# A context split in two parts and a weight load two steps later in the prologue of an attention and expert block

## The chip, the cores and the metric

The kernel runs on one core of one Trainium2 chip, in one launch. The metric is the device time of an execution in microseconds; three executions are given before the change. The profile is of one further execution.

## The reference

The input is x, 16 sequences of 64 tokens of width 256 (1024 tokens in all), and a context of the same shape. A gated attention block comes first: two kinds of attention, one over the tokens themselves (q, k, v) and one over the context (qx, kx, vx), each with 16 query heads over 8 key heads of width 128, with norms over each head, and with inputs rounded to an 8-bit grid. Both results go through one output projection. Then a mixture of 16 experts, of which each token takes two, beside a shared one.

```python
ln_out = _ln(_layernorm(x), ln_w, ln_b)
q  = _ln(linear_fp8(ln_out, wq));  k = _ln(linear_fp8(ln_out, wk));  v = linear_fp8(ln_out, wv)
core = gqa(q, k, v)
qx = _ln(linear_fp8(ln_out, wqx)); kx, vx = split(ctx @ w_kv_x.T); kx = _ln(kx)
xout = gqa(qx, kx, vx)
x = x + tanh(g_xattn) * (fp8(concat([core, xout]) / smooth) @ wproj.T) * scale
x = x + tanh(g_ffn) * experts(_layernorm(x))
```

## The kernel before

The 1024 tokens are 8 tiles of 128. Each tile is worked in four steps c = 0 to 3, so the attention has 32 steps n = 4t + c. A step projects four banks of 512 columns (BANKS, in the list's order): in c = 0 and 1 k, q, q, v; in c = 2 and 3 kx, qx, qx, vx of the context. Each engine has its own program with a function step(t, c), and in each the work of several steps is interleaved: step n projects for n, transposes heads of n-1, does the scores and the softmax of n-2, and the values of n-3; the output projection of n-4 follows (output, L1020). The order in each engine is written out by hand, and semaphores tie the engines together. run_steps writes out tile 0 (n = 0 to 3) and tile 7, and loops over the tiles between.

Tile 0 is the prologue. In it the weights, loaded in bf16, are also folded (fold, L905: centred by a matrix product, scaled, split into a high and a low f16 part by ScalarE, VectorE and POOL), always one step ahead of the projection that reads them.

A context projection (project, L953) multiplies the high part of the context by both parts of the weights and the low part by the high one. ctx_st is the context as loaded, f32, 2 x 1024 columns per partition, in reg2; ctxh and ctxl are its f16 parts. POOL makes them in context_halves (L509 a cast, L511 a subtraction), in its step 0; TensorE waits for ctx_ready ahead of the context banks of tile 0.

POOL runs in order. Its steps, as far as they matter: inputs_big (L524) in c = 2, normalise (L561, the softmax's division), variance (L535, L537), coefficients (L543 to L549, behind ScalarE's roots, L715 and L717), norm_bank twice (L555), then in step 0 context_halves, in c = 0 inputs_over_scale (L491, the scaled inputs of the next tile), in c = 2 inputs_grid (L529), and in step 0 load_output_weights (L486), which loads wp, 2 MB in SBUF, for the output projection. Its landing raises ld_wp. Two engines wait for that: TensorE at the end of its step 3,

```python
                if isinstance(n, int) and n == NU - 1:
                    pe.wait_ge(ld_wp, 16)
```

(L1113, L1114; NU is 4), and SyncE before it fills the scratch table zbuf (L443 to L446), which the experts' scatter needs near the end.

Of the kernel before, what the change touches and what calls it, by code (L numbers as in the profile page):

```python
# [29 lines left out]
ALU = mybir.AluOpType  # L30
# [3 lines left out]
P = 128  # L34
NB, S, H = 16, 64, 256
TOK = NB * S
NT = TOK // P
HC = H // P
# [48 lines left out]
def ge(eng, sem, value):  # L87

    if isinstance(value, int) and value <= 0:
        return  # L90
    eng.wait_ge(sem, value)


def live(n, back):

    return not isinstance(n, int) or 0 <= n - back < 4 * NT
# [21 lines left out]
def build(nc, x, cols, rowc, ident, cen, tri, slot, ctxT, wkvN, wqN, wkN, wvN, wqxN, wpT, rwT, wffn, out):  # L118
    ctx = ExitStack()
    with ctx:  # L120
# [6 lines left out]
        def sem(name):  # L127
            return ctx.enter_context(nc.semaphore(name))
# [32 lines left out]
        ctxh = arena[:, 32768:34816].rearrange("p (c t) -> p c t", c=HC)  # L161
        ctxl = arena[:, 34816:36864].rearrange("p (c t) -> p c t", c=HC)
# [17 lines left out]
        ctx_st = reg2[:, :]  # L180
# [109 lines left out]
        def low_on(engine, j):  # L290

            return len([i for i in range(j + 1) if (i in BY_POOL) == (engine == "pool")])
# [57 lines left out]
        ctx_hi = sem("ctx_hi")  # L350
        ctx_ready = sem("ctx_ready")
# [126 lines left out]
        def _(gp):  # L478
# [4 lines left out]
            def load_output_weights():  # L483

                gp.wait_ge(ld_wkv, 16)
                gp.dma_start(wp[:, :, :], wpT.rearrange("(h p) o -> p h o", p=P)).then_inc(ld_wp, 16)  # L486

            def inputs_over_scale(T):
                gp.wait_ge(xT_evac, 4)
                ge(gp, xgrid_done, T)  # L490
                gp.tensor_tensor(xin[:, :].rearrange("p (j c t) -> p j c t", j=4, c=HC),  # L491
                                 xT[:, :, bass.ds(T * P, P)].unsqueeze(1).to_broadcast([P, 4, HC, P]),
                                 sinv[:, :].rearrange("p (j c) -> p j c", j=4).unsqueeze(3)
                                 .to_broadcast([P, 4, HC, P]), ALU.mult).then_inc(xin_done, 1)
# [7 lines left out]

            gp.wait_ge(prep_done, 1)

            def context_halves():

                gp.wait_ge(ld_ctx, 16)
                high = ctxh[:, :, :].rearrange("p c t -> p (c t)")
                gp.tensor_copy(high, ctx_st).then_inc(ctx_hi, 1)  # L509
                gp.wait_ge(ctx_hi, 1)  # L510
                gp.tensor_tensor(ctxl[:, :, :].rearrange("p c t -> p (c t)"), ctx_st, high, ALU.subtract)\  # L511
                  .then_inc(ctx_ready, 1)

            def chained(sem, ins, count):

# [5 lines left out]
            def inputs_big(T):  # L521

                gp.wait_ge(xmag_done, T + 1)
                gp.tensor_tensor(xin16, xin[:, :], xm[:, :], ALU.add).then_inc(xbig_done, 1)  # L524

            def inputs_grid(T):

                gp.wait_ge(xbig_done, T + 1)
                gp.tensor_tensor(xq[:, bass.ds(T * XW, XW)], xin16, xm[:, :], ALU.subtract).then_inc(xgrid_done, 1)  # L529

            def variance(n, x):

                gp.wait_ge(bn_done, n + 1)
                ge(gp, coef_done, n)
                gp.tensor_tensor(va[:, :], st[:, :, 2], epsc[:, x, :], ALU.add).then_inc(var_done, 1)  # L535
                gp.wait_ge(var_done, n + 1)
                gp.tensor_tensor(vw[:, :], va[:, :], newt[:, 0, :], ALU.mult).then_inc(achain, 1)  # L537

            def coefficients(n):

                gp.wait_ge(achain, n + 1)
                gp.wait_ge(root_done, n + 1)
                chained(nchain, gp.tensor_tensor(nw[:, 0, :], vw[:, :], r0[:, :], ALU.mult), 3 * n + 1)  # L543
                chained(nchain, gp.tensor_tensor(nw[:, 1, :], nw[:, 0, :], r0[:, :], ALU.mult), 3 * n + 2)
                chained(nchain, gp.tensor_tensor(nw[:, 0, :], nw[:, 1, :], newt[:, 1, :], ALU.add), 3 * n + 3)
                ge(gp, norm0_done, n)
                ge(gp, norm1_done, n)
                ge(gp, norm2_done, n)
                gp.tensor_tensor(cw[:, :], nw[:, 0, :], r0[:, :], ALU.mult).then_inc(coef_done, 1)  # L549

            def norm_bank(n, c, i):

                r = raw[c % 2][i].rearrange("p (h d) -> p h d", d=D)
                gp.wait_ge(coef_done, n + 1)
                gp.tensor_tensor(r, r, cw[:, 4 * i:4 * i + 4].unsqueeze(2).to_broadcast([P, 4, D]), ALU.mult)\  # L555
                  .then_inc((norm0_done, norm1_done, norm2_done)[i], 1)

            def normalise(w, s):
                gp.wait_ge(rinv_done, w + 1)
                ge(gp, probT_done, w - 1)  # L560
                gp.tensor_tensor(probn[s].rearrange("p (g t) -> p g t", t=S),  # L561
                                 prob[s].rearrange("p (g t) -> p g t", t=S),
                                 rinv[:, s, :].unsqueeze(2).to_broadcast([P, 8, S]),
                                 ALU.mult).then_inc(probn_done, 1)

            def step(t, c):
                n = NU * t + c
                proj, attend = live(n, 0), live(n, 2)
                if c == 2 and live(n, -NU):
                    inputs_big(t + 1)  # L570
                if attend:
                    normalise(n - 2, c % 2)
                if proj:
                    variance(n, c // 2)
                    coefficients(n)
                    norm_bank(n, c, 1)
                    norm_bank(n, c, 2)
                if isinstance(n, int) and n == 0:
                    context_halves()
                if c == 0 and live(n, -NU):  # L580
                    inputs_over_scale(t + 1)
                if c == 2 and live(n, -NU):
                    inputs_grid(t + 1)
                if isinstance(n, int) and n == 0:
                    load_output_weights()

            def twin_rows(t0, t1):
# [14 lines left out]

            last = NU * NT
            run_steps(gp, step)
            twin_rows(0, 6)
            normalise(last - 2, 0)
# [283 lines left out]
        def _(pe):  # L890
# [41 lines left out]
            def project(t, c, i):  # L932
                kind, b = BANKS[4 * c + i]
                n = NU * t + c
                if i == 1:
                    ge(pe, v_full, n)
                else:
                    ge(pe, proj_evac, 3 * n + (0, 0, 1, 2)[i])
                ps = proj_ps[i % 2][:, :]
                first = isinstance(t, int) and t == 0  # L940
                if first:
                    j = FOLDS.index((kind, b, 1))
                    pe.wait_ge(fold_lo, low_on("dve", j))
                    ge(pe, fold_pool, low_on("pool", j))
                k = 0
                if kind in ("kx", "vx"):
                    if first:
                        pe.wait_ge(ctx_ready, 1)
                    o = (G * D if kind == "vx" else 0) + 512 * b
                    for a, w in ((ctxh, wkvh), (ctxh, wkvl), (ctxl, wkvh)):  # L950
                        for ch in range(HC):
                            lhs = a[:, ch, bass.ds(t * P, P)]
                            mm = pe.matmul(ps, lhs, w[:, ch, o:o + 512], start=(k == 0), stop=(k == 5))  # L953
                            k += 1
                else:
                    j = XORDER.index(kind)
                    pe.wait_ge(xgrid_done, t + 1)
                    for ch in range(HC):
                        lhs = xq[:, bass.ds(t * XW + (j * HC + ch) * P, P)]
                        for w in (whi, wlo):  # L960
                            mm = pe.matmul(ps, lhs, w[kind][:, ch, 512 * b:512 * b + 512],  # L961
                                           start=(k == 0), stop=(k == 3))
                            k += 1
                mm.then_inc(proj_done, 1)
# [107 lines left out]
            def step(t, c):  # L1072
                n, before = NU * t + c, (c - 1) % NU
                proj, heads, attend = live(n, 0), live(n, 1), live(n, 2)
                if proj:
                    project(t, c, 0)
# [10 lines left out]
                if proj:  # L1087
                    project(t, c, 1)
# [6 lines left out]
                if proj:  # L1095
                    project(t, c, 2)
# [610 lines left out]
```

## Time and profile before

| | us |
|---|---|
| median of three executions | 460.78 |
| lowest and highest | 459.07, 462.51 |
| profiled execution, its own time | 462.56 |
| its span in the trace | 460.8 |

The span is from the first to the last instruction of the profiled execution. The engines are TensorE (PE, with its weight loads as PEld), VectorE (DVE), ScalarE (ACT), GpSimd (POOL) and SyncE (SP). Times in the rows are microseconds from the start of the span unless marked ns. A row of a timeline names the tiles that an instruction writes and reads; in square brackets stands how long the engine was idle before it and what ended that. The clock is the share of TensorE's full clock that was granted.

### The profile page before, as it was taken

How to read it: one execution, taken by the hardware profiler on the slowest of the kernel's cores; microseconds unless marked ns; L12 is line 12 of the kernel's file. 1: busy time of each engine (PE TensorE's matmuls, PEld its weight loads, DVE VectorE, ACT ScalarE, POOL GpSimd, SP SyncE). 2: the span in 40 equal slices, each digit the busy share in tenths (PEclk: the TensorE clock that was granted, in tenths of full speed). 3: DMA queues.
4: the chain of work that ended last, by engine and by line, in shares of the span. 5: the costliest groups of instructions: out<-in, count | busy, mean ns of one | idle time of the engine just before them, and what ended most of it. 6: DMA issues, size and time to landing. Idle time of an engine off the chain costs nothing.

```text
span 460.8 us, 10282 instructions
## 1 busy us (share of the span) xinstructions
PE 407.7 (88%) x3126; PEld 314.1 (68%) x3126; DVE 362.4 (79%) x820; ACT 295.0 (64%) x621; POOL 286.7 (62%) x412
## 2 busy tenths in 40 slices
PE   0477899999999999999999999999998497999970
PEld 0345567777777777777777777777687396999960
DVE  4767979998898999999989899999998851323346
ACT  2488787767767777777776777776983213566620
POOL 2068856885687676688578767765564742367750
PEclk9989999999999999999999999999999778999995
DMA  8940947999950000000000000000086213344308
GB/s 210 271 181 2 121 65 242 260 282 281 256 159 0 0 0 0 0 0 0 0 0 0 0 0 0 0 1 1 1 339 279 87 62 111 113 126 138 104 15 260
DMA packets 34812, 45.68 MB, mean 99 GB/s; under 512 B 3034, under 2 KB 32223, under 8 KB 33888
## 3 DMA queue, kind: packets, MB, share of 16 engines
q1 hardware_dynamic: 26512, 35.48, 25.9%
q0 software_dynamic: 6992, 9.46, 9.3%
q10 hardware_dynamic: 1280, 0.41, 0.4%
q8 instruction: 14, 0.23, 0.2%
q14 instruction: 14, 0.11, 0.1%
HBM read 28.34 MB, written 24.32 MB: 114 GB/s over the span
## 4 chain that ended last, share of the span: by engine, by line
PE 74%; DVE 10%; DMA 5%; ACT 3%; POOL 3%; issue 3%; SPq 0%; POOLq 0%; ACTq 0%; DVEq 0%
PE proj_ps L961 16%; PE score_ps L988 12%; PE proj_ps L953 8%; PE pv_ps L1010 7%; PE out_ps L1020 6%; PE headT_ps L979 6%; PE proj_ps L1126 4%; PE headT_ps L1126 3%; PE score_ps L979 3%; PE probT_ps L996 3%; DMA cenf<-in_cen 2%; PE pv_ps L1141 2%; PE score_ps L1141 1%; DMA wp_sb<-ybuf 1%; DVE arena L1314 1%
## 5 line engine op out<-in xcount | busy, mean ns | idle before, releaser
L961 PE MATMUL proj_ps<-arena 128*128 128x512 f16 x384 | 99.0, 380 | 3.0 <-DVE arena L1359 3.0
L1367 DVE BATCH_NORM_STATS2 st<-rot 128x6 f32<-128x256 f32 x192 | 72.8, 421 | 14.3 <-ACT rot L703 13.3
L703 ACT ACTIVATE rot<-proj_ps 128x512 f32<-128x512 f32 x96 | 56.4, 587 | 20.8 <-PE proj_ps L961 19.1
L555 POOL TENSOR_TENSOR rot<-rot,cw 128x512 f32<-128x512 f32 x64 | 67.7, 1079 | 2.5
L988 PE MATMUL score_ps<-kT,qT 128*128 128x64 f32 x512 | 62.4, 275 | 0.7 <-ACT qT L738 0.5
L988 PEld LDWEIGHTS score_ps<-kT,qT 128*128 128x128 f32 x512 | 59.6, 192 | 3.5 <-ACT qT L738 2.7
L724 ACT ACTIVATE rot<-rot,cw 128x128 f32<-128x128 f32 x128 | 40.9, 391 | 30.8 <-POOL cw L549 30.8
L961 PEld LDWEIGHTS proj_ps<-arena 128*128 (+1 forms) x384 | 37.6, 102 | 27.0 <-issue 3.2
L561 POOL TENSOR_TENSOR reg<-reg,rinv 128x512 f32<-128x512 f32 x32 | 33.4, 1045 | 31.5 <-DVE rinv L1387 31.5
L953 PE MATMUL proj_ps<-arena 128*128 128x512 f16 x192 | 46.7, 379 | 0.6 <-POOL arena L511 0.6
L633 POOL DMA_INDIRECT ybuf<-arena,bslot x32 | 31.5, 983 | 19.8 <-issue 13.4
L543 POOL TENSOR_TENSOR nw<-vw,r 128x12 f32<-128x12 f32 x32 | 10.4, 324 | 48.6 <-ACT r L717 48.6
L1010 PEld LDWEIGHTS pv_ps<-reg,vv 64*128 64x128 f32 x512 | 31.1, 187 | 12.7 <-issue 12.0
L1394 DVE TENSOR_TENSOR yv<-pv_ps,smi 128x512 bf16<-128x512 f32 x62 | 39.4, 677 | 0.0
L979 PE MATMUL headT_ps<-idf,rot 128*128 128x128 f32 x256 | 38.6, 273 | 0.4 <-ACT kT L738 0.4
L1020 PE MATMUL out_ps<-wp_sb,reg 128*128 128x256 bf16 x256 | 34.0, 276 | 4.3 <-DVE reg L1337 3.5
L1010 PE MATMUL pv_ps<-reg,vv 64*128 64x128 f32 x512 | 37.2, 285 | 0.0
L979 PEld LDWEIGHTS headT_ps<-idf,rot 128*128 128x128 f32 x256 | 30.4, 141 | 6.5 <-issue 0.6
L743 ACT ACTIVATE reg<-reg 128x512 f32<-128x512 f32 x32 | 20.1, 627 | 20.5 <-DVE reg L1378 20.5
L1020 PEld LDWEIGHTS out_ps<-wp_sb,reg 128*128 128x128 bf16 x256 | 22.7, 98 | 10.6 <-DVE reg L1337 3.9
L953 PEld LDWEIGHTS proj_ps<-arena 128*128 (+1 forms) x192 | 18.7, 98 | 16.2 <-issue 0.8
L738 ACT ACTIVATE qT<-headT_ps,colv 128x512 f32<-128x512 f32 x32 | 24.9, 780 | 0.8 <-PE headT_ps L979 0.8
(228 smaller groups left out, 872.7 us busy)
## 6 DMA issues: line engine op xcount, KB each, us to landing
zbuf<-fill SPq DMA_DIRECT2D x1, 16576.5 KB, 65.0
arena<-in_wffn SPq DMA_DIRECT2D x4, 1536.0 KB, 13.5
arena<-zbuf SPq DMA_DIRECT2D x31, 128.5 KB, 2.1
wkv_stage<-in_wkvN SPq DMA_DIRECT2D x1, 2048.0 KB, 15.1
wp_sb<-in_wpT POOLq DMA_DIRECT2D x1, 2048.0 KB, 15.6
wp_sb<-ybuf SPq DMA_DIRECT2D x8, 256.0 KB, 4.8
xs<-in_x SPq DMA_DIRECT2D x2, 512.0 KB, 5.2
vv<-in_wqN POOLq DMA_DIRECT2D x1, 1024.0 KB, 12.4
```

What stands on the lines that cost most here:

```text
L555: gp.tensor_tensor(r, r, cw[:, 4 * i:4 * i + 4].unsqueeze(2).to_broadcast([P, 4, D]), ALU.mult)\
L561: gp.tensor_tensor(probn[s].rearrange("p (g t) -> p g t", t=S), prob[s].rearrange("p (g t) -> p g t", t=S), rinv[:, s, :].unsqueeze(2).to_ ...
L703: act.activation(raw[c % 2][i], proj_ps[i % 2][:, :], ACT.Copy).then_inc(proj_evac, 1)
L724: ins = act.activation(r, r, ACT.Copy, scale=cw[:, h:h + 1])
L953: mm = pe.matmul(ps, lhs, w[:, ch, o:o + 512], start=(k == 0), stop=(k == 5))
L961: mm = pe.matmul(ps, lhs, w[kind][:, ch, 512 * b:512 * b + 512], start=(k == 0), stop=(k == 3))
L979: mm = pe.transpose(dst, raw[c % 2][i][:, h * D:(h + 1) * D], idf[:, :])
L988: mm = pe.matmul(score_ps[:, (2 * g + b) * S:(2 * g + b + 1) * S], qT[:, s, 2 * g + b, :], kT[:, s, g, b * S:(b + 1) * S], start=True, sto ...
L1010: mm = pe.matmul(pv_ps[b][:, g * P:(g + 1) * P], vv[rows, u, g * D:(g + 1) * D], pT[rows, g * P:(g + 1) * P], start=True, stop=True)
L1020: mm = pe.matmul(out_ps[:, 0:H], catq[u % 2][:, h * P:(h + 1) * P], wp[:, 8 * u + h, :], start=(u == 0 and h == 0), stop=(u == NU - 1 and ...
L1367: ins = ve.bn_stats(st[:, 4 * i + h:4 * i + h + 2, :].rearrange("p h s -> p (h s)"), raw[c % 2][i][:, h * D:(h + 2) * D].rearrange("p (h d ...
L1394: ins = ve.tensor_tensor(y3[:, :, b * S:(b + 1) * S], pv_ps[b][:, :].rearrange("p (h t) -> p h t", t=S), smi[:, 8 * u:8 * u + 8].unsqueeze ...
```

## The change

context_halves takes a range of tiles. In POOL's step 0 it splits the columns of tile 0 only (256 of 2048 per partition); a second call in step 1, behind that step's norms, splits the columns of tiles 1 to 7. Each call raises ctx_ready by one. TensorE waits for ctx_ready of 1 in tile 0, and of 2 ahead of each context bank of tiles 1 to 7, where there was no such wait. The load of the output weights moves from the end of POOL's step 0 to the end of its step 2. TensorE's and SyncE's waits for ld_wp stay where they are.

```diff
@@ -502,14 +502,14 @@
 
             gp.wait_ge(prep_done, 1)
 
-            def context_halves():
-
+            def context_halves(part, t0, t1):
+
+                high, low, full = [c[:, :, t0 * P:t1 * P] for c in
+                                   (ctxh, ctxl, ctx_st.rearrange("p (c t) -> p c t", c=HC))]
                 gp.wait_ge(ld_ctx, 16)
-                high = ctxh[:, :, :].rearrange("p c t -> p (c t)")
-                gp.tensor_copy(high, ctx_st).then_inc(ctx_hi, 1)
-                gp.wait_ge(ctx_hi, 1)
-                gp.tensor_tensor(ctxl[:, :, :].rearrange("p c t -> p (c t)"), ctx_st, high, ALU.subtract)\
-                  .then_inc(ctx_ready, 1)
+                gp.tensor_copy(high, full).then_inc(ctx_hi, 1)
+                gp.wait_ge(ctx_hi, part + 1)
+                gp.tensor_tensor(low, full, high, ALU.subtract).then_inc(ctx_ready, 1)
 
             def chained(sem, ins, count):
 
@@ -576,12 +576,14 @@
                     norm_bank(n, c, 1)
                     norm_bank(n, c, 2)
                 if isinstance(n, int) and n == 0:
-                    context_halves()
+                    context_halves(0, 0, 1)
+                if isinstance(n, int) and n == 1:
+                    context_halves(1, 1, NT)
                 if c == 0 and live(n, -NU):
                     inputs_over_scale(t + 1)
                 if c == 2 and live(n, -NU):
                     inputs_grid(t + 1)
-                if isinstance(n, int) and n == 0:
+                if isinstance(n, int) and n == 2:
                     load_output_weights()
 
             def twin_rows(t0, t1):
@@ -944,8 +946,7 @@
                     ge(pe, fold_pool, low_on("pool", j))
                 k = 0
                 if kind in ("kx", "vx"):
-                    if first:
-                        pe.wait_ge(ctx_ready, 1)
+                    pe.wait_ge(ctx_ready, 1 if first else 2)
                     o = (G * D if kind == "vx" else 0) + 512 * b
                     for a, w in ((ctxh, wkvh), (ctxh, wkvl), (ctxl, wkvh)):
                         for ch in range(HC):
```

## Rows read from the trace of the kernel before

**Rows 1.** The page's first line: span and instructions.

```profile
span 460.8 us, 10282 instructions
```

**Rows 2.** Windows: length, busy of each engine, granted clock, DMA share, GB/s.

```profile
60.00:320.00 260.00, 259.43 (x2017) 191.45 (x2018) 238.75 (x503) 189.81 (x416) 184.41 (x267) 1.00 0.26 67
```

**Rows 3.** Timeline of TensorE, prologue: start, duration, line, operation, idle before, releaser.

```profile
45.28 1.45 PE L953 MATMUL proj_ps<-arena 128*128 128x512 f16 x6 [0.56 <-POOL arena L511]
...
47.59 2.05 PE L905 MATMUL pv_ps<-cenf,wkv_stage 128*128 128x128 f32 x16 [0.86 <-DVE arena L1314]
...
59.44 0.60 PE L996 MATMUL probT_ps<-idf,reg 128*128 128x128 f32 x4
...
67.85 1.03 PE L961 MATMUL proj_ps<-arena 128*128 128x512 f16 x4
```

**Rows 4.** Timeline of POOL, 0 to 70 us, same columns.

```profile
3.08 0.58 POOL L481 DMA_DIRECT2D arena<-in_wqxN  x1
...
39.08 1.89 POOL L509 CAST arena<-reg 128x2048 f16<-128x2048 f32 x1
41.05 4.08 POOL L511 TENSOR_TENSOR arena<-reg,arena 128x2048 f16<-128x2048 f32 x1
45.09 1.89 POOL L491 TENSOR_TENSOR xin<-xT,sinv 128x1024 bf16<-128x1024 f32 x1
46.93 1.77 POOL L486 DMA_DIRECT2D wp_sb<-in_wpT  x1
48.72 0.26 POOL L535 TENSOR_TENSOR va<-st,epsc 128x12 f32<-128x12 f32 x1
...
50.86 2.04 POOL L555 TENSOR_TENSOR rot<-rot,cw 128x512 f32<-128x512 f32 x2
52.86 2.12 POOL L524 TENSOR_TENSOR xin<-xin,xm 128x1024 f16<-128x1024 bf16 x1
56.15 1.04 POOL L561 TENSOR_TENSOR reg<-reg,rinv 128x512 f32<-128x512 f32 x1 [1.17 <-DVE rinv L1387]
...
64.08 2.13 POOL L529 TENSOR_TENSOR arena<-xin,xm 128x1024 f16<-128x1024 f16 x1
```

**Rows 5.** Groups of POOL by form: busy time, mean ns, idle before.

```profile
L501 POOL TENSOR_TENSOR arena<-reg,arena 128x512 f16<-128x512 f32 x4 | 4.6, 1154 | 0.3
...
L499 POOL CAST arena<-reg 128x512 f16<-128x512 f32 x4 | 2.4, 609 | 23.4 <-ACT reg L679 23.4
```

**Rows 6.** Timeline of ScalarE, 46 to 50 us, columns as in TensorE's.

```profile
46.16 0.77 ACT L738 ACTIVATE qT<-headT_ps,colv 128x512 f32<-128x512 f32 x1
...
49.01 0.21 ACT L715 ACTIVATE vl<-va 128x12 f32<-128x12 f32 x1 [2.08 <-POOL va L535]
```

**Rows 7.** Windows as in Rows 2; last, landing of the output weights' load.

```profile
26.00:27.00 1.00, 0.33 (x6) 0.16 (x3) 0.51 (x1) 1.00 (x3) 0.00 (x0) 1.00 1.17 493
...
49.00:50.00 1.00, 1.00 (x12) 1.00 (x11) 0.82 (x3) 0.95 (x4) 0.71 (x3) 1.00 0.27 26
...
57.00:58.00 1.00, 1.00 (x9) 0.87 (x8) 1.00 (x2) 0.62 (x3) 0.57 (x3) 1.00 1.46 200
...
61.00:62.00 1.00, 1.00 (x12) 1.00 (x11) 0.70 (x2) 0.75 (x2) 0.77 (x4) 1.00 0.48 65
...
DMA to landing us min/median/max: 15.6/15.6/15.6
```

**Rows 8.** TensorE resuming: timeline; windows with PE busy, clock, share, GB/s.

```profile
368.13 0.69 PE L1038 MATMUL out_ps<-idf,arena 128*128 128x128 f32 x2 [3.38 <-DVE arena L1486]
...
368.00:369.00 1.00, 0.87 (x3) 0.50 0.37 132
...
373.00:374.00 1.00, 1.00 (x7) 0.56 0.37 132
...
387.00:388.00 1.00, 0.63 (x4) 0.77 0.81 244
...
390.00:391.00 1.00, 1.00 (x7) 0.53 0.07 23
```

## The prediction

> **What bounds the kernel now.** I read the page first for the span [rows 1], then the windows: from 60 to 320 us TensorE is busy 259.43 of 260 us, while no other engine passes 239 [rows 2]. In that stretch a delay of TensorE has no slack to vanish in: whatever moves the start of the steady stretch moves the end of the kernel by as much. So the question is when TensorE leaves the prologue (steps 0 to 3, the first tile) and starts step 4. In its timeline that is the k projection at 67.85 [rows 3]. Two rows of the prologue show TensorE late: 0.56 us before the first context projection, waiting for POOL's subtraction, and 0.86 us before the fold that follows [rows 3]. On POOL's timeline the reader should see one unbroken run from 39.08 to 52.86: split of the context, scaled inputs of the next tile, load of the output weights, then at last the variance of step 1 [rows 4]. ScalarE is done with its last head at 46.16 + 0.77 = 46.93 and starts the logarithm of step 1 only at 49.01, right after POOL's variance [rows 4, 6]. POOL is what is late there, by some 2 us.
>
> The last thing to read is what lies ahead of 67.85 unseen: at the end of its step 3 TensorE waits for ld_wp (L1114). The load was issued by POOL at 46.93 [rows 4] and landed 15.6 us later, at 62.5 [rows 7]. The wait is met 5.3 us early, and so leaves no row.
>
> **Part 1, the split.** Before: cast 41.05 - 39.08 = 1.97 and subtraction 45.09 - 41.05 = 4.04, together 6.0 us for 2048 columns [rows 4]. The first tile has 256 columns. A line through the 512-column casts and subtractions (609 and 1154 ns) [rows 5] and these 2048-column ones (1.89 and 4.08) [rows 4] gives 0.40 and 0.66, about 1.1 us with the gap between them. So ctx_ready reaches 1 at 40.2 instead of 45.1, and POOL is 4.9 us earlier. The first context projection could start 0.56 us earlier, the fold after it up to 0.86 more. The other 1792 columns cost 1.76 + 3.55 = 5.3 us by the same lines, now behind the norms of step 1. Nothing is saved in total; the work moves by a step.
>
> **Part 2, POOL's new order.** The scaled inputs (1.9) end at 42.1 and the variance of step 1 waits for nobody by the time ScalarE is free at 46.93. From the logarithm's start to the norms' start was 50.86 - 49.01 = 1.85 us [rows 4, 6], the norms take 2.0: they end at 46.93 + 1.85 + 2.0 = 50.8 instead of 52.86. Then POOL's own work is what paces it: rest of the context to 56.1, inputs_big 2.1 to 58.2, normalise 1.0 to 59.2, variance to end of norms 52.86 - 48.72 = 4.14 to 63.3, inputs_grid 2.1 to 65.4 [rows 4]. What waits behind the 5.3 us is the normalise of the first softmax (56.15 before, 58.2 after); its reader, TensorE's probability transposes at 59.44 [rows 3], could have come 1.9 us earlier and now starts at about 59.2. So of a gain of 2 us only 0.2 to 0.8 us is left on TensorE by step 3.
>
> **Part 3, the load of the output weights.** It moves from the end of POOL's step 0 to the end of step 2, so from 46.93 to 65.4. It had 67.85 - 46.93 = 20.9 us ahead of its reader and took 15.6; it now has about 2. Its length in the new place is the disputed term. The windows of one us show its bytes from the one of 49 to 50 to the one of 61 to 62, in the middle at about 200 GB/s with a summed share of 1.46 of the 16 engines [rows 7]: the engines were full with it alone, so a quieter moment would not make it faster. Its issue held POOL for 1.77 us, against 0.58 for the fourth weight load at the start [rows 4]; if that is 0.58 again the landing comes 1.2 us sooner. Bounds: 65.4 + 15.6 = 81.0 and 79.8; I take the middle, 80.4, as neither of the two rows is nearer (VectorE is neither idle there nor in the operations it had at 47). The Trainium skill (SBUF — State Buffer, section "SBUF: two separate sides") says that a load issued by GpSimd can be held up in writing its descriptors while VectorE runs a two-port operation; by it the upper end, 81.0 or a little more, would be the likelier one, and the 1.77 us agrees with it without proving it.
>
> TensorE therefore stands at L1114 from about 67 to 80.4. What is queued behind the wait is everything of step 4; the other engines finish step 3 and then stand too. SyncE's fill of zbuf waits for ld_wp as well (L443) and starts some 9 us later; its reader is the scatter at the end of the kernel, over 200 us away, so it costs nothing. Step 4 starts 80.4 - 67.85 = 12.55 us later (bounds 11.95 and 13.15), and that contains the gains of parts 1 and 2, which only lengthen the wait.
>
> **Part 4, the clock behind the stall.** After shorter idle times of TensorE the granted clock falls to 0.50, the lower of its two levels (1.2 of 2.4 GHz): around the resumption at 387 it was at half for 0.46 + 1 + 1 + 0.94 = 3.4 us (the two windows between the rows are at 0.50), and after 368.1, where it had already fallen before the work resumed, until 373.9, for 5.75 us [rows 8]. At half speed that costs 1.7 and 2.9 us. The step 4 work is gapless like both; after 13 us of idle the clock will have fallen already, as in the second row, though that had longer gaps ahead of it. I take 2.3, with 0 as the floor (no fall) and 2.9 as the upper end.
>
> **Part 5, the waits in the loop.** The four context banks of tiles 1 to 7 each get one more wait, 28 in all, always met. All satisfied waits of some 27 steps together left 0.57 us idle [rows 2], so 28 more cost between 0 and 0.6; I take 0.1.
>
> **Sum.** 12.55 + 2.3 + 0.1 = 14.95 us. The profiled run took 462.56, its span 460.8, so 1.8 us lie around the span, untouched; it sits at the top of the three runs and the median is 460.78. Predicted: 460.78 + 14.95 = 475.7 us. From the bounds: 460.78 + 11.95 = 472.7 to 460.78 + 13.15 + 2.9 + 0.6 = 477.4; the runs shown spread by 1.7 to either side, which makes 471 to 479.
>
> **Rivals.** (a) *The transfer is quicker in its new place.* The best rate in the prologue is 493 GB/s, in the window of 26 to 27 us [rows 7]. 2.1 MB at that rate take 4.3 us; with 2.8 us before the first bytes and 0.6 behind the last, as now, the load would land at 65.4 + 7.7 = 73.1. TensorE would wait 6 us, step 4 would start 5.25 us late, with 1.7 for the clock: 467.7. Against it: those 493 GB/s came with a share of 1.17, while this load needs 1.46 for 200 GB/s; it is bound by something other than bytes. The Trainium skill (DMA: Bandwidth & Descriptors, section "Anatomy of one DMA — SWDGE (gpsimd) path") fits a GpSimd-issued load at 2.0 us plus its bytes over 436 GB/s, an estimate of 6.8 us here; by that rule landing would be at 72.2 and the time 466.8. The trace's 15.6 us for this very load speaks against it. Chance 0.05.
>
> (b) *TensorE never stands at L1114*, because the load lands before TensorE comes to it at about 67. Then only parts 1 and 2 count: 0.2 to 0.85 us, 460.0, not slower. It decides at a load of 67 - 65.4 = 1.6 us from issue to landing, or at a POOL that reaches the load before 51.4. The rows give 15.6, and POOL's norms of step 1 alone end at 50.8, with 14.6 us of work behind them. Chance 0.03.
>
> (c) *The load is slower than bounded*, because POOL is held up in its 1792-column subtraction or in writing the descriptors, beside VectorE's work. Each us of it adds a us; from 3 us on the time is above 479. POOL's subtraction at 41.05 ran beside VectorE at the rate that the line assumes, which speaks against it. Chance 0.05.
>
> **How the numbers follow.** The forecast has 0.87, (a) 0.05, (b) 0.03, (c) 0.05. The range of the forecast, 471 to 479, leaves 0.13 out; I add half a us at the top for (c): 471 to 479.5. One per cent, 4.6 us, is about what a measurement of this kernel can tell from no change. Faster by over that needs a gain that the prologue doesn't hold, 0.01; within it is (b) and the mildest part of (a), 0.04; slower 0.95.
>
> **What the changed profile would show.** POOL's first subtraction in some 0.7 us, ending near 40.3, TensorE's 0.56 us before the first context projection gone; the norms of step 1 ending near 50.8, then a cast and a subtraction of 1.7 and 3.5 us; the load of the output weights issued at 64 to 67; one idle time of TensorE of 12 to 14 us before the first projection of step 4, released by that load; the granted clock at 0.50 for 3 to 6 us behind it; from there the timeline of before, shifted. The prediction is wrong if the load lands much sooner than 14 us from issue, if POOL reaches it much earlier than 64, or if the time lost comes back between 85 and 320 us, which would mean that TensorE's 259.43 of 260 was not its own limit.

## The result and the profile after

The change made the kernel slower: 479.54 us in the median (474.98 to 483.06, ten runs) against 460.64 for the kernel before on the same chip, a ratio of 1.0376 [1.0334, 1.0418]. The ratio goes by means and leaves out the run of 483.06 us, taken as one in a slower state, so it stands for 17.3 us where the medians differ by 18.9. Forecast were 475.7 us and 471 to 479.5: the direction and the mechanism held, the sum of 14.95 us was short by 2.4 to 4 us, and the median lies 0.04 us above the range. The profiled execution of the changed kernel took 474.79 us (span 473.0), below all ten; a second profile of the same code, further down, took 483.68 us (span 481.9), above all ten. Both are needed to see where the sum was off.

The first loads of an execution land up to 3 us earlier or later, whatever the kernel (that of cenf took 11.3 us in the first trace of the kernel before, 7.9 and 11.2 us in the two of the change): the norms of POOL's step 0 (the first L555) start at 37.10 and 36.29 in the two traces of the kernel before, at 34.18 and 37.40 in the two of the change. So points of the prologue are counted from there, in the first trace of the kernel before from this row of POOL to this one of TensorE:

```profile
37.10 2.04 POOL L555 TENSOR_TENSOR rot<-rot,cw 128x512 f32<-128x512 f32 x2
```

```profile
73.05 1.05 PE L1020 MATMUL out_ps<-wp_sb,reg 128*128 128x256 bf16 x8
```

POOL's timeline of the changed kernel answers to [rows 4]; lines behind the diff are a few higher (L512 is the subtraction, L962 the projection, L997 the probability transposes, L1021 the output product).

```profile
34.18 2.04 POOL L555 TENSOR_TENSOR rot<-rot,cw 128x512 f32<-128x512 f32 x2
36.16 0.40 POOL L510 CAST arena<-reg 128x256 f16<-128x256 f32 x1
36.64 0.67 POOL L512 TENSOR_TENSOR arena<-reg,arena 128x256 f16<-128x256 f32 x1
...
45.76 2.04 POOL L555 TENSOR_TENSOR rot<-rot,cw 128x512 f32<-128x512 f32 x2
47.74 1.68 POOL L510 CAST arena<-reg 128x1792 f16<-128x1792 f32 x1
49.50 3.60 POOL L512 TENSOR_TENSOR arena<-reg,arena 128x1792 f16<-128x1792 f32 x1
53.06 2.13 POOL L524 TENSOR_TENSOR xin<-xin,xm 128x1024 f16<-128x1024 bf16 x1
55.14 1.49 POOL L561 TENSOR_TENSOR reg<-reg,rinv 128x512 f32<-128x512 f32 x1
...
63.11 1.77 POOL L486 DMA_DIRECT2D wp_sb<-in_wpT  x1
```

The split of tile 0 takes 0.40 and 0.67 us, the norms of step 1 start 11.6 us behind those of step 0 (13.8 before), then the rest of the split holds POOL for 5.3 us, and the load is issued 28.93 us behind the norms of step 0, against 9.83 before. TensorE's timeline answers to [rows 3]:

```profile
41.63 1.46 PE L954 MATMUL proj_ps<-arena 128*128 128x512 f16 x6
...
56.69 0.66 PE L997 MATMUL probT_ps<-idf,reg 128*128 128x128 f32 x4 [1.99 <-POOL reg L561]
...
79.03 1.88 PE L962 MATMUL proj_ps<-arena 128*128 128x512 f16 x4 [12.81 <-DMA wp_sb<-in_wpT]
...
85.77 1.05 PE L1021 MATMUL out_ps<-wp_sb,reg 128*128 128x256 bf16 x8
```

The first context projection no longer waits (no bracket at 41.63). The probability transposes wait 2.0 us for POOL's normalise. Then come the 12.81 us that decide: TensorE stands until the output weights have landed, 15.9 us behind their issue. Step 4 starts 44.85 us behind the norms of step 0, against 30.75 before. The windows of one us (length, TensorE's busy time, granted clock, DMA share, GB/s) and the row of the load's landing show the rest:

```profile
59.00:60.00 1.00, 1.00 (x5) 0.50 0.00 0
...
69.00:70.00 1.00, 0.00 (x0) 0.50 1.35 182
...
79.00:80.00 1.00, 0.97 (x3) 0.50 0.42 143
...
82.00:83.00 1.00, 1.00 (x9) 0.78 1.05 345
```

```profile
DMA to landing us min/median/max: 15.5/15.5/15.5
```

The clock falls to half, its 1.2 GHz level, during the stall and stays there until 82.4, 3.4 us into step 4; it had also fallen behind the 2.0 us ahead of the probability transposes. From 90 us on the steady stretch is as before [rows 2], so nothing is given back:

```profile
90.00:320.00 230.00, 229.88 (x1784) 169.33 (x1782) 212.82 (x447) 166.86 (x363) 164.51 (x234) 1.00 0.24 60
```

### The profile page after: what moved, and what is told of

The parts are those of the page before. It is cut to its first block, busy times and chain, and to the rows that moved or that the text cites. A ratio compares the mean times of both kernels' runs of the same rounds, so it can differ in the third digit from the quotient of the medians.

```text
span 473.0 us, 10312 instructions
## 1 busy us (share of the span) xinstructions
PE 412.7 (87%) x3126; PEld 317.1 (67%) x3126; DVE 362.1 (77%) x820; ACT 294.6 (62%) x621; POOL 287.9 (61%) x414
## 4 chain that ended last, share of the span: by engine, by line
PE 71%; DVE 9%; DMA 8%; POOL 4%; ACT 4%; issue 3%; SPq 0%; POOLq 0%; ACTq 0%; DVEq 0%
PE proj_ps L962 16%; PE score_ps L989 11%; PE proj_ps L954 7%; PE pv_ps L1011 7%; PE out_ps L1021 6%; PE headT_ps L980 5%; PE proj_ps L1127 4%; DMA wp_sb<-in_wpT 3%; PE headT_ps L1127 3%; PE probT_ps L997 3%; PE score_ps L980 3%; DMA cenf<-in_cen 2%; PE pv_ps L1142 2%; PE score_ps L1142 1%; DMA wp_sb<-ybuf 1%
## 5 line engine op out<-in xcount | busy, mean ns | idle before, releaser
L962 PE MATMUL proj_ps<-arena 128*128 128x512 f16 x384 | 101.1, 387 | 15.8 <-DMA wp_sb<-in_wpT 12.8
L705 ACT ACTIVATE rot<-proj_ps 128x512 f32<-128x512 f32 x96 | 56.4, 588 | 38.6 <-PE proj_ps L962 37.1
L555 POOL TENSOR_TENSOR rot<-rot,cw 128x512 f32<-128x512 f32 x64 | 67.7, 1079 | 2.5
L962 PEld LDWEIGHTS proj_ps<-arena 128*128 (+1 forms) x384 | 38.0, 103 | 40.9 <-issue 17.9
L989 PE MATMUL score_ps<-kT,qT 128*128 128x64 f32 x512 | 63.5, 278 | 0.3
L989 PEld LDWEIGHTS score_ps<-kT,qT 128*128 128x128 f32 x512 | 60.9, 195 | 2.7 <-ACT qT L740 2.0
L954 PE MATMUL proj_ps<-arena 128*128 128x512 f16 x192 | 46.7, 379 | 0.0
L1021 PE MATMUL out_ps<-wp_sb,reg 128*128 128x256 bf16 x256 | 34.9, 282 | 3.5 <-DVE reg L1338 3.5
L1021 PEld LDWEIGHTS out_ps<-wp_sb,reg 128*128 128x128 bf16 x256 | 23.2, 100 | 10.3 <-DVE reg L1338 3.9
L954 PEld LDWEIGHTS proj_ps<-arena 128*128 (+1 forms) x192 | 18.8, 98 | 15.5
## 6 DMA issues: line engine op xcount, KB each, us to landing
wp_sb<-in_wpT POOLq DMA_DIRECT2D x1, 2048.0 KB, 15.5
```

The costliest lines, as they stand in the source:

```text
L705: act.activation(raw[c % 2][i], proj_ps[i % 2][:, :], ACT.Copy).then_inc(proj_evac, 1)
L989: mm = pe.matmul(score_ps[:, (2 * g + b) * S:(2 * g + b + 1) * S], qT[:, s, 2 * g + b, :], kT[:, s, g, b * S:(b + 1) * S], start=True, sto ...
L1021: mm = pe.matmul(out_ps[:, 0:H], catq[u % 2][:, h * P:(h + 1) * P], wp[:, 8 * u + h, :], start=(u == 0 and h == 0), stop=(u == NU - 1 and ...
```

## The experiments

Each was timed beside the kernel before, and each has a trace; its rows of a timeline have the columns of [rows 3]. Three numbers of the traces are compared: from the norms of step 0 to the first output product (35.95 and 35.96 us in the two traces of the kernel before, 51.59 in the changed one); the stall at the wait for ld_wp; and from the first output product to the end (387.75 and 389.15 before, 387.23 in the changed one).

**The split alone.** Edit of the changed kernel:

```diff
-                if isinstance(n, int) and n == 2:
+                if isinstance(n, int) and n == 0:
                     load_output_weights()
```

> The context split in two as in the change, the load of the output weights back in step 0. Theory A (the load's landing against TensorE's wait sets the whole change): no idle time of TensorE at the wait for ld_wp; ratio to before 0.998 to 1.000, the 0.2 to 0.85 us that the prologue can gain. Theory B (the split itself costs, by POOL's 5.3 us behind the norms of step 1, which hold up the first softmax, or by the 28 more waits): above 1.005.

Measured: 462.61 us, 1.0012 [0.9973, 1.0051]. No stall at the wait for ld_wp: the split is not what costs 18.9 us. It gains nothing either. Its trace, of an execution of 465.8 us, shows why:

```profile
60.17 0.65 PE L997 MATMUL probT_ps<-idf,reg 128*128 128x128 f32 x4 [1.99 <-POOL reg L561]
60.67 3.37 PE L989 MATMUL score_ps<-kT,qT 128*128 128x64 f32 x16
...
76.36 1.05 PE L1021 MATMUL out_ps<-wp_sb,reg 128*128 128x256 bf16 x8
```

TensorE waits the same 2.0 us ahead of the probability transposes, and the scores behind them take 3.37 us where they take 1.90 at the full clock: here the clock was at half for 6.8 us, and the first output product came 2.7 us later than before (38.67).

**The load alone.** Edit of the kernel before:

```diff
-                if isinstance(n, int) and n == 0:
+                if isinstance(n, int) and n == 2:
                     load_output_weights()
```

> The kernel before with only the load of the output weights moved to the end of step 2. Theory A: the load is issued near 66 us (or as much earlier as the first loads land earlier), lands 15.6 us later, TensorE idle for 13 to 14 us: ratio 1.035 to 1.045, as for the whole change or up to 1 us more. Theory B: part of the change's time was the split's, so ratio under 1.030.

Measured: 479.06 us, 1.0348 [1.0294, 1.0402], where the whole change has 1.0376: all of the loss, within the intervals.

```profile
82.45 1.89 PE L961 MATMUL proj_ps<-arena 128*128 128x512 f16 x4 [14.12 <-DMA wp_sb<-in_wpT]
...
91.44 1.05 PE L1020 MATMUL out_ps<-wp_sb,reg 128*128 128x256 bf16 x8
```

The stall is 14.1 us, and from the restart to the first output product 9.0 us pass in place of 5.2.

**The load in step 1, ahead of the rest of the split.** Edit of the changed kernel (and the load of step 2 taken out):

```diff
                 if isinstance(n, int) and n == 1:
+                    load_output_weights()
                     context_halves(1, 1, NT)
```

> The change, but the load of the output weights in step 1, ahead of the second part of the split. Theory A: issued at 50.8, landing at 66.4, against TensorE's arrival at about 67: no idle time or under 1 us, ratio 0.998 to 1.004. If the lateness of the load is not what costs, the ratio stays above 1.02.

Measured: 467.03 us, 1.0097 [1.0060, 1.0133]. The stall at the wait for ld_wp is gone, as expected; the time is not what was expected (0.998 to 1.004). POOL's rows, then TensorE's, in an execution of 471.5 us:

```profile
51.24 1.77 POOL L486 DMA_DIRECT2D wp_sb<-in_wpT  x1
...
60.86 1.48 POOL L561 TENSOR_TENSOR reg<-reg,rinv 128x512 f32<-128x512 f32 x1
```

```profile
62.40 1.12 PE L996 MATMUL probT_ps<-idf,reg 128*128 128x128 f32 x4 [4.21 <-POOL reg L561]
63.31 3.52 PE L988 MATMUL score_ps<-kT,qT 128*128 128x64 f32 x16
...
79.92 1.05 PE L1020 MATMUL out_ps<-wp_sb,reg 128*128 128x256 bf16 x8
```

The issue of the load holds POOL for 1.77 us, now ahead of the normalise that the first softmax waits for. TensorE waits 4.2 us for it, then works for 9.7 us at half the clock. First output product at 42.23. My expectation had looked only at the landing.

**The load in step 1, behind the rest of the split.** The same two lines in the other order.

> The change, but the load of the output weights in step 1, behind the second part of the split: between the changed kernel (issue at the end of step 2) and the one with the load ahead of that part. Theory A: issue near 56.7, landing near 72.6, TensorE idle for 4 to 5 us at the wait, clock at half behind it for 3.4 or 6.8 us, ratio 1.013 to 1.020. If the time does not follow the landing: as with the load ahead of it, about 1.010.

Measured: 466.99 us, 1.0126 [1.0075, 1.0177]: just below the expected range, and by another way than expected.

```profile
58.07 1.11 PE L996 MATMUL probT_ps<-idf,reg 128*128 128x128 f32 x4 [3.77 <-POOL reg L561]
...
70.00 1.03 PE L961 MATMUL proj_ps<-arena 128*128 128x512 f16 x4
...
75.20 1.05 PE L1020 MATMUL out_ps<-wp_sb,reg 128*128 128x256 bf16 x8
```

No stall for the load (issued at 52.64, it was there before TensorE came to step 4 at 70.00), since TensorE had been held 3.77 us by the normalise and had run at half the clock behind that. So there is no linear price for each us of a later load: in these two runs the cost is POOL's 1.77 us ahead of the first normalise, on top of the split's 5.3, and the half clock behind that wait; in the changed kernel it is the landing.

**TensorE kept busy in the stall.** Edit of the changed kernel; the products go into the output bank, which is not in use then, and nothing reads them:

```diff
                 if isinstance(n, int) and n == NU - 1:
+                    for _ in range(54):
+                        pe.matmul(out_ps[:, :], xq[:, 0:P], whi["k"][:, 0, 0:512], start=True, stop=True)
                     pe.wait_ge(ld_wp, 16)
```

> The change, with 54 products that nobody reads (128x512, into the bank of the output projection, about 11.7 us at full clock) ahead of TensorE's wait for ld_wp, so that it isn't idle there. The landing is the same, so this takes away only the fall of the clock behind the stall. Theory A1 (the predicted 14.95 us was short because the clock behind the stall costs more than 2.3 us in a part of the executions): the times move together, ratio 1.029 to 1.033, and the runs no longer spread over 475 to 481 us. Theory A2 (the spread comes from elsewhere): ratio stays at 1.035 to 1.04 with the same spread, or falls by 1.8 us with the same spread.

Measured: 478.29 us (473.03 to 478.86, six runs), 1.0330 [1.0272, 1.0389].

```profile
71.09 11.82 PE L1116 MATMUL out_ps<-arena 128*128 128x512 f16 x54
83.47 1.03 PE L962 MATMUL proj_ps<-arena 128*128 128x512 f16 x4 [0.56 <-DMA wp_sb<-in_wpT]
...
88.56 1.05 PE L1021 MATMUL out_ps<-wp_sb,reg 128*128 128x256 bf16 x8
```

The stall is filled to 0.56 us, and step 4 takes 5.09 us to the first output product, as before the change: without idle time no fall of the clock. That is 1.65 and 4.1 us less than in the two traces of the change. But the load took 16.5 us from issue to landing here, 1 us more than in those, for which no run shows the cause (16.3 us in the next run). So the first output product, 50.95 us behind the norms of step 0, comes only 0.6 and 3.1 us earlier than in the two. The ratio's interval overlaps with that of the change, so the time alone doesn't settle what the clock cost; the rows do. The narrower spread that was expected did not show beyond doubt: five of six runs lie within 2.1 us, one is 3.8 us below them.

**The wait later.** Edit of the changed kernel, in output (the wait at the end of step 3 is taken out):

```diff
                 if u == 0:
                     ge(pe, res_done, tile)
+                    pe.wait_ge(ld_wp, 16)
```

> The change, with TensorE's wait for ld_wp moved from the end of step 3 to just ahead of the first output product of each tile. Step 4's k projection, transposes, scores, q projection and values (5.2 us before) now run ahead of the wait. Theory A (the landing is what sets the end): TensorE idle 7 to 8 us in place of 12.8, the first output product near 83.5 to 84 counted from a prologue like that of the kernel before, ratio 1.022 to 1.028. If something else than the landing held step 4, the ratio stays above 1.033.

Measured: 473.37 us, 1.0249 [1.0203, 1.0296], as expected; the stall is 1 to 2 us longer than expected, and the first output product comes at least 1 us earlier (45.38 us behind the norms of step 0).

```profile
79.58 1.86 PE L1022 MATMUL out_ps<-wp_sb,reg 128*128 128x256 bf16 x8 [9.12 <-DMA wp_sb<-in_wpT]
```

TensorE does the work of step 4 that stands ahead of the product first (5.2 us before) and then stands 9.1 us; the product starts 16.5 us behind the issue of the load (63.11 here too). The landing sets the end, and the early place of the wait had cost some 6 us of it (1.0376 against 1.0249).

**The changed kernel again.**

> The changed kernel once more, unaltered, for a second trace of it and its time beside the kernel before on one chip. Two traces so far (of the change and of the load moved alone) give 15.6 and 17.8 us from the norms of step 0 to the first output product, 6.7 and 9.0 us of these from the resumption to that product against 5.2 before. Theory A: stall and clock as in one of the two, ratio 1.033 to 1.040. Theory B (much of the 18.9 us lies behind the prologue): from the first output product to the end 390 us or more, against 387.75 before.

The 15.6 and 17.8 us are how much later than before the first output product comes (51.59 and 53.77 against 35.95). Measured: 480.64 us, 1.0394 [1.0346, 1.0442].

```profile
59.90 0.94 PE L997 MATMUL probT_ps<-idf,reg 128*128 128x128 f32 x4 [2.00 <-POOL reg L561]
...
82.22 1.88 PE L962 MATMUL proj_ps<-arena 128*128 128x512 f16 x4 [11.15 <-DMA wp_sb<-in_wpT]
...
91.43 0.83 PE L1021 MATMUL out_ps<-wp_sb,reg 128*128 128x256 bf16 x6
```

```profile
90.00:91.00 1.00, 1.00 (x10) 0.57 1.10 324
```

Step 4 starts 44.82 us behind the norms of step 0, as in the first trace (44.85), although the stall is 11.15 us here and 12.81 there: TensorE came to it later, having run at half the clock ahead of it. The landing alone counts. Behind the restart the clock stays at half until 90.9, 8.6 us against 3.4, and step 4 needs 9.21 us to the first output product against 6.74. From there to the end are 390.47 us.

**The kernel before again.**

> The kernel before once more, unaltered, for a second trace of it. From its first output product to its end 387.75 us in the first trace; 387 to 391 in the ones of the other kernels. Theory A (the falls of the clock at the seam between attention and experts come and go with the execution, not with the change): the second trace has 387 to 391 too, with a fall of the clock some 272 us behind the first output product in some executions. Theory B (they come from the change's later prologue): 387.5 to 388, no such fall. The start up to the norms of step 0, 37.1 in the first trace, is 34 or 37.

Measured: 460.91 us, and 0.9978 [0.9951, 1.0006] against itself; that much the ratios can be off. One window of the second trace and, below it, of the first:

```profile
345.00:346.00 1.00, 1.00 (x7) 0.50 1.04 442
```

```profile
345.00:346.00 1.00, 1.00 (x10) 1.00 0.96 406
```

In one execution of the unchanged code the clock falls at 345, at the seam between attention and experts, and in the other it does not. How much is lost up to the experts can be read from their first transposes, here in the first and the second trace of the kernel before and in the second of the change:

```profile
387.37 0.94 PE L1166 MATMUL out_ps<-idf,arena 128*128 128x128 f32 x4 [3.41 <-DMA arena<-zbuf]
```

```profile
389.16 0.95 PE L1166 MATMUL out_ps<-idf,arena 128*128 128x128 f32 x4 [3.69 <-DMA arena<-zbuf]
```

```profile
408.39 1.09 PE L1167 MATMUL out_ps<-idf,arena 128*128 128x128 f32 x4 [3.81 <-DMA arena<-zbuf]
```

They start 314.32, 316.91 and 316.96 us behind the first output product: the second trace of the kernel before loses 2.6 us up to there, as much as the second of the change. From there to the end pass 73.43, 72.24 and 73.51 us. So neither the fall at the seam, which both traces of the change have as well, some 272 us behind the first output product, nor the longer end of the second one is the change's doing: each of the two is in a trace of the unchanged code.

**The split in POOL's gap.** Load in step 0; the split of tiles 1 to 4 where POOL waits for ScalarE in step 1, that of 5 to 7 behind the norms (TensorE's wait is then for 3):

```diff
                     variance(n, c // 2)
+                    if isinstance(n, int) and n == 1:
+                        context_halves(1, 1, 5)
                     coefficients(n)
...
-                    context_halves(1, 1, NT)
+                    context_halves(2, 5, NT)
```

> The load of the output weights in step 0 as before; the context split in three: tile 0 in step 0, tiles 1 to 4 in step 1 between the variance and the coefficients, where POOL of the changed kernel stood idle for 4.1 us, tiles 5 to 7 behind the norms. Theory A (the split alone gave nothing because its 5.3 us held up the first softmax: 2.0 us of idle time of TensorE ahead of the probability transposes, and the clock at half behind it): no idle time at the probability transposes, no fall of the clock before 100 us, first output product 1 to 2 us earlier than before, ratio 0.994 to 0.998. Rival (a split in time gives nothing whatever its place): the idle time of 2 us stays or moves, ratio 0.999 to 1.004.

Measured: 460.23 us, 0.9978 [0.9948, 1.0008], no more than the kernel before against itself. First output product at 35.66, 0.3 us earlier than before where 1 to 2 us were expected. The wait at the probability transposes is gone; a new one stands ahead of the fold. TensorE's row, then VectorE's:

```profile
45.75 1.16 PE L909 MATMUL pv_ps<-cenf,wkv_stage 128*128 128x128 f32 x8 [1.38 <-DVE arena L1317]
```

```profile
42.41 3.29 DVE L1317 SCALAR_TENSOR_TENSOR arena<-wkv_stage,arena 128x512 f16<-128x512 f32 x2 [1.06 <-ACT arena L683]
```

VectorE's two subtractions from wkv_stage took 3.29 us beside POOL's split; in the changed kernel, with POOL idle, the pair took 1.29, and the later pair, beside POOL's split and inputs_big, 3.47:

```profile
42.19 1.29 DVE L1315 SCALAR_TENSOR_TENSOR arena<-wkv_stage,arena 128x512 f16<-128x512 f32 x2 [1.06 <-ACT arena L681]
...
53.71 3.47 DVE L1315 SCALAR_TENSOR_TENSOR arena<-wkv_stage,arena 128x512 f16<-128x512 f32 x2 [0.61 <-ACT arena L681]
```

The Trainium skill (SBUF — State Buffer, section "Who interferes with whom") says that a VectorE instruction with two inputs in SBUF and a GpSimd instruction that reads SBUF exclude each other for a whole instruction; these rows agree (POOL's subtraction beside the 3.29 us ran from 42.70 to 45.15). In the kernel before the same pair took 3.04 us, beside POOL's scaled inputs (45.09 to 46.98), which fits the 0.86 us that TensorE waited ahead of the fold in [rows 3]:

```profile
45.11 3.04 DVE L1314 SCALAR_TENSOR_TENSOR arena<-wkv_stage,arena 128x512 f16<-128x512 f32 x2 [1.06 <-ACT arena L679]
```

**The split by halves of the rows.** Load in step 0; behind the norms of step 1 only the first 128 rows of tiles 1 to 7, the second 128 in step 2, where POOL waits for ScalarE too, and one wait on VectorE ahead of its first write into the buffer that holds the context as loaded (two more arguments of context_halves choose the rows):

```diff
                     variance(n, c // 2)
+                    if isinstance(n, int) and n == 2:
+                        context_halves(2, 1, NT, 1, 2)
                     coefficients(n)
...
-                    context_halves(1, 1, NT)
+                    context_halves(1, 1, NT, 0, 1)
...
+                if isinstance(n, int) and n == 3:
+                    ve.wait_ge(ctx_ready, 3)
```

> The load of the output weights in step 0 as before; the context split in three: tile 0 in step 0; the first half of the rows (chunk 0) of tiles 1 to 7, 2.8 us, in step 1 behind the norms; the second half, 2.8 us, in step 2 between the variance and the coefficients, where POOL of the split in two waited 3 us for ScalarE. Theory A (the split's gain is lost only where POOL is late for the first softmax or stands in VectorE's way at the fold of the value weights): no idle time at the probability transposes, none of 1.4 us ahead of the fold as with the split in the gap of step 1, first output product 34.0 to 34.8 us behind the norms of step 0 (35.95 before), ratio 0.993 to 0.998. Rival (the prologue's end is set by ScalarE and VectorE, whatever POOL does): 35.5 or more, ratio 0.998 to 1.002.

Measured: 459.50 us, 0.9956 [0.9935, 0.9978]: faster than the kernel before by 2 us, and by 1.4 us than the same kernel once more, timed beside it (460.91).

```profile
47.72 0.93 POOL L510 CAST arena<-reg 128x896 f16<-128x896 f32 x1
48.73 1.89 POOL L512 TENSOR_TENSOR arena<-reg,arena 128x896 f16<-128x896 f32 x1
...
54.44 1.39 POOL L510 CAST arena<-reg 128x896 f16<-128x896 f32 x1
55.91 1.89 POOL L512 TENSOR_TENSOR arena<-reg,arena 128x896 f16<-128x896 f32 x1
```

```profile
54.51 0.60 PE L999 MATMUL probT_ps<-idf,reg 128*128 128x128 f32 x4
...
68.45 1.05 PE L1023 MATMUL out_ps<-wp_sb,reg 128*128 128x256 bf16 x8
```

No wait ahead of the probability transposes (54.51 has no bracket), no fall of the clock before 100 us, the first output product at 34.28, 1.7 us earlier than before. The time agrees with that, but its interval overlaps with that of the kernel before against itself, so the gain rests on the rows of the trace.

## Why the prediction was right in its mechanism and short in its size

**What bounds the kernel (right).** TensorE's steady stretch has no slack, and the wait for ld_wp, which left no row before, is what broke. The load moved alone gives the whole loss, the split alone none of it.

**Part 1 (right).** 0.40 and 0.67 us for the first tile, 1.68 and 3.60 for the rest, and from start to start 1.76 and 3.56, against a forecast of 0.40, 0.66, 1.76 and 3.55.

**Part 2 (right in order, short by 0.6 us).** The load is issued 28.93 us behind the norms of step 0, forecast 28.3 (65.4 - 37.1). The normalise took 1.49 us in place of the 1.04 of [rows 4], and the first row of the variance behind it 0.66 in place of 0.26; both ran beside VectorE's held-up subtractions (53.71 to 57.18). The wait at the probability transposes was in the forecast as a start at 59.2; that the clock falls behind it was not. In the changed kernel this costs nothing, since the stall swallows it; in the split alone it took back the gain.

**Part 3 (the mechanism right, the term mis-sized).** Taken were 12.55 us, measured 14.1 in both traces. 0.6 is the issue above. About 0.5 is the landing, where I took the middle of 14.4 and 15.6: it came after 15.5 and 15.4 us. The last 0.4 to 0.5 lie between the landing and TensorE's first product, which the sum had at nothing. The issue took 1.77 us in every trace, in the middle of the prologue and at the end of step 2, beside other work of VectorE each time, so the 0.58 of the loads at the start was the wrong row to lean on. That VectorE held up the writing of the descriptors, by which the upper end would have been the likelier one, finds no support: the landing did come near that end, but in the first trace of the change VectorE was idle for 0.89 us of the issue (63.11 to 64.88), and it took 1.77 us all the same.

```profile
64.28 0.76 DVE L1368 BATCH_NORM_STATS2 st<-rot 128x6 f32<-128x256 f32 x2 [0.89 <-ACT rot L705]
```

Rival (a), a quicker transfer, did not come, nor did the 6.8 us estimated from the Trainium skill (DMA: Bandwidth & Descriptors, section "Anatomy of one DMA — SWDGE (gpsimd) path"): the middle of the transfer ran at 200 GB/s with a share of 1.46 again. Rival (b), no stall, did not come, and of rival (c), POOL or the load held up, only the 0.6 us of the issue did. SyncE's fill of zbuf, which waits for the same load, starts later as forecast (the 345 GB/s in the window of 82 to 83 us are its bytes) and costs nothing that shows: from the first output product to the end pass 387.23 us against 387.75.

**Part 4 (mechanism right, mis-sized).** I took one value, 2.3 us, with 2.9 as the end. Measured were 1.5 in the first trace (6.74 - 5.20) and 4.0 in the second (9.21 - 5.20). The upper end was taken from a stretch of 5.75 us at half; the stretch behind the restart was 8.6 us in the second trace and 8.2 with the load moved alone.

**Part 5 (right).** From 90 to 320 us TensorE is busy for 229.88 of 230 us; the 28 waits cost nothing that shows.

**The sum.** First trace: 14.1 + 1.54 - 0.52 (behind the first output product, 387.23 - 387.75) = 15.1, and with the prologue's start 2.9 us earlier the 12.2 us between the spans. Second trace: 14.1 + 4.0 + 2.7 = 20.8, and 0.3 for the start: 21.1 between the spans. The 2.7 are not a term of the change as far as the runs show: the two traces of the kernel before differ by 2.6 us at the seam and by 1.2 us behind it. The middle of the two sums is 18.0, and the means of the ten runs differ by 17.8; the medians differ by more, 18.9, since the times fall into two groups, four runs from 474.98 to 476.31 us and six from 479.39 to 483.06. What stays open is why the clock stays at half for 3.4 us in one execution and for 8.6 us in another.

## What to carry to other kernels

Before a load is moved, subtract its issue-to-landing row from the time that its reader leaves it: a wait that is met leaves no row, and here 5.3 us of unseen slack stood against a move of 19. Then follow the issue itself: its 1.8 us of POOL took the split kernel from a ratio of 1.001 to 1.010 without any late landing, since they stood ahead of the one instruction that TensorE was waiting for. The split in time showed a gain here only where POOL waited anyway and did not hold up VectorE's reads.

## What the runs showed that was not expected

Behind the same 2.0 us of idle time ahead of the probability transposes the granted clock fell to half for 3.4 us in one trace, for 6.8 us in three, and in one (the later wait) not at all, so that a short wait can cost more behind it than in it: the split alone lost 2.7 us in its trace, although its prologue had been ahead of the one before. How long the clock stays down differs from one execution of the same code to the next (3.4 and 8.6 us behind the same wait), 2.5 us of the spread of the changed kernel (475 to 484 us); the landing of the first loads gives 3 more, the stretch from the first output product to the experts up to 2.6.
